# Second layer's experts: rows by token instead of by slot, routing and expert loop in one block, half of the low parts on GpSimd

## The edit

- `Scratch` of layer 1 becomes `TokenScratch`: `rows` holds the 2048 token rows in order, written by eight direct DMAs of two tiles each during attention; the clearing of the slot buffer goes. `results` holds 2048 token rows and then spare rows for slots with no token.
- `SlotTokens` works out on DVE, with 16 matmuls, which token sits in each slot. `TokenLanes` gathers a slot tile's rows by token with an indirect DMA and delivers its results by token with another, both on GpSimd. `combine` then loads results with four direct DMAs.
- Routing, splitting and the loop stand in one block. 16 pieces instead of 12 are split in attention; of the other 16, DVE makes the low part of the even ones and GpSimd that of the odd ones. The weight copies into the loop's buffers wait for all of them.

```diff
-            else:
-                feed.sync(sp, 0, 0)
-                feed.sync(sp, 0, 1)
-                for i in range(1, feed.chunks // 2):
-                    for n in range((i - 1) * clearing.strips // 7, i * clearing.strips // 7):
-                        clearing.sync(sp, n)
-                    feed.sync(sp, i, 0)
-                    feed.sync(sp, i, 1)
-                clearing.finish(sp)
+            for i in range(feed.chunks // 2):
+                feed.sync(sp, i, 0)
+                feed.sync(sp, i, 1)
+                if i >= 5:
+                    store_rows(i - 5)
+            for b in range(feed.chunks // 2 - 5, BATCH):
+                store_rows(b)
...
+    def vector_spread(self, dve, chain):          # SlotTokens
...
+        chain(dve.tensor_tensor(self.begun[:, :, :], self.firsts.unsqueeze(1).to_broadcast(shape),
+                                position.unsqueeze(2).to_broadcast(shape), ALU.is_le))
+        chain(dve.tensor_reduce(self.lane[:, :], self.begun[:, :, :], AX_X, ALU.add))
...
+        for h in range(2):
+            at = slice(half * h, half * h + half)
+            chain(dve.tensor_tensor(self.lows[:, at, :], self.lanes.unsqueeze(1).to_broadcast([P, half, P]),
+                                    self.lane[:, at].unsqueeze(2).to_broadcast([P, half, P]), ALU.is_equal))
...
+    def gather(self, pool, j):                    # TokenLanes
+        wait(pool, self.turned, j - self.AHEAD + 1)
+        pool.indirect_dma_start(out=self.rows[:, j % self.AHEAD, :], out_offset=None, in_=self.scratch.rows,
+                                in_offset=bass.IndirectOffsetOnAxis(ap=self.tokens.source[:, j:j + 1], axis=0)).then_inc(
+            self.rows_loaded[j % self.AHEAD], 16)
...
+        for j in range(self.n):
+            if j + self.AHEAD < self.n:
+                self.gather(pool, j + self.AHEAD)
+            if j >= 1:
+                deliver(j - 1)
...
+            if by_token:                          # combine, sync
+                for g in range(groups):
+                    for k in range(sort.picks):
+                        sp.dma_start(targets[k][:, per * g:per * g + per, :],
+                                     scratch.tiles_of_results(k * TILES + per * g, per)).then_inc(gathered[g], 16)
...
             @block.gpsimd                         # relu_experts
             def _(pool):
-                pool.wait_ge(sort.slots_ready, 1)
-                for t in range(TILES):
-                    scatter_rows(pool, sort.slot[0], t, chip.keep, scratch, scattered)
-                pool.wait_ge(scattered, 16 * TILES)
+                for c in range(1, slots, 2):
+                    low_part(pool, c)
+                lanes.gpsimd_first(pool)
+                for c in range(slots + 1, pieces, 2):
+                    low_part(pool, c)
+                lanes.gpsimd_loop(pool)
...
+                sort.vector_slots(dve, chain, [mask], rank_bank, count_bank)
+                tokens.vector_spread(dve, chain)
+                sort.vector_experts(dve, chain)
+                dve.sem_inc(experts_ready, 1)
+                tokens.vector_source(dve, chain, token_bank)
+                for c in range(0, pieces, 2):
+                    low_part(dve, c)
+                for q in range(slots):
+                    dve.wait_ge(w_split[q], pieces // slots)
+                dve.sem_inc(weights_ready, 1)
+                tokens.vector_target(dve, chain, token_bank)
...
-        part = 3 * width // EXPERTS
+        part = 4 * width // EXPERTS
```

More of the change, by code:

```diff
@@ L1028, in scalar_copy, with multi_head_attention @@
                        ACT.Copy).then_inc(self.copied, 1)
-def multi_head_attention(chip, given, layer, gate, norm_args, feed, clear=None, areas=()):
+def multi_head_attention(chip, given, layer, gate, norm_args, feed, store=None, areas=()):
     nc = chip.nc
@@ L1050, in multi_head_attention @@
         norm = RowNorm(st, n_bank, **norm_args(st))
-        clearing = Clearing(st, clear, 16) if clear is not None else None
         w, kT, qT, first_q = given.w, given.kT, chip.xnT, given.queries_ahead
@@ L1086, in _, with store_rows @@
         def _(sp):
-            if clearing is None:
+            if store is None:
                 feed.sync_all(sp)
-            else:
-                feed.sync(sp, 0, 0)
-                feed.sync(sp, 0, 1)
-                for i in range(1, feed.chunks // 2):
-                    for n in range((i - 1) * clearing.strips // 7, i * clearing.strips // 7):
-                        clearing.sync(sp, n)
-                    feed.sync(sp, i, 0)
-                    feed.sync(sp, i, 1)
-                clearing.finish(sp)
+                return
+            def store_rows(b):
+                if b < last_b - 1:
+                    sp.wait_ge(norm.kept, TPB * b + TPB)
+                else:
+                    sp.wait_ge(norm.kept_last, TPB * (b - last_b + 1) + TPB)
+                sp.dma_start(store.tiles_of_rows(TPB * b, TPB), chip.keep[:, TPB * b:TPB * b + TPB, :]).then_inc(
+                    store.rows_stored, 16)
+            for i in range(feed.chunks // 2):
[5 more added lines that the diff above has]
+                store_rows(b)
         @block.tensor
@@ L1339, in slower_constants @@
                 norm.vector_signs(dve)
-                if clearing is not None:
-                    clearing.vector(dve)
                 if not key_bias:
@@ L2619, with __init__, tiles_of_rows, tiles_of_results @@
 class Scratch:
[L2622 to L2625, removed]
+    def __init__(self, nc, name, rows, results):
+        self.rows = nc.dram_tensor(f"{name}_rows", [rows, DIM], F32, kind="Internal").ap()
+        self.results = nc.dram_tensor(f"{name}_results", [results, DIM], F32, kind="Internal").ap()
+class TokenScratch(Scratch):
+    def __init__(self, nc, name, picks):
+        super().__init__(nc, name, TOKENS, picks * TOKENS + slot_tiles(picks) * P)
+        self.rows_stored = nc.alloc_semaphore(name=f"{name}_rows_stored")
+    def tiles_of_rows(self, t, n):
+        return self.rows[t * P:(t + n) * P, :].rearrange("(t p) d -> p t d", p=P)
+    def tiles_of_results(self, t, n):
+        return self.results[t * P:(t + n) * P, :].rearrange("(t p) d -> p t d", p=P)
 def slot_tiles(picks):
@@ L2734, in vector_experts, with __init__, sync, tensor @@
         chain(dve.tensor_copy(self.packed_of[:, :], packed))
+class SlotTokens:
+    def __init__(self, st, big, sort, scratch):
+        self.sort, self.scratch, n = sort, scratch, sort.tiles
+        self.consts = st.sb("slot_consts", [P, P + n + 1 + TILES + 1 + n])
+        at = np.cumsum([0, P, n + 1, TILES, 1, n])
+        self.lanes, self.firsts, self.tile_rows, self.row, self.spare = (
+            self.consts[:, at[k]:at[k + 1]] for k in range(5))
+        self.begun = big.sb("slots_begun", [P, TILES, n + 1])
+        self.lows = big.sb("slot_lows", [P, TILES, P], BF16)
+        self.spread = big.sb("slot_spread", [P, TILES, 3, n], BF16)
+        self.lane = st.sb("slot_lane", [P, TILES])
+        self.token, self.place = st.sb("slot_token", [P, n]), st.sb("slot_place", [P, n])
+        self.source, self.target = (st.sb(nm, [P, n], I32) for nm in ("slot_source", "slot_target"))
+        self.loaded, self.lows_ready, self.summed = (st.sem(nm) for nm in ("slot_consts_loaded", "slot_lows_ready", "slot_summed"))
+        self.source_ready, self.target_ready = st.sem("slot_source_ready"), st.sem("slot_target_ready")
+    def sync(self, sp, a):
+        sp.dma_start(self.consts[:, :], a["slot_consts"]).then_inc(self.loaded, 16)
+    def vector_spread(self, dve, chain):
+        n, half = self.sort.tiles, TILES // 2
+        position = self.sort.position[:, :]
+        dve.wait_ge(self.loaded, 16)
+        dve.wait_ge(self.scratch.rows_stored, 16 * BATCH)
+        shape = [P, TILES, n + 1]
+        chain(dve.tensor_tensor(self.begun[:, :, :], self.firsts.unsqueeze(1).to_broadcast(shape),
+                                position.unsqueeze(2).to_broadcast(shape), ALU.is_le))
+        chain(dve.tensor_reduce(self.lane[:, :], self.begun[:, :, :], AX_X, ALU.add))
+        chain(dve.scalar_tensor_tensor(out=self.lane[:, :], in0=self.lane[:, :], scalar=-float(P), in1=position,
+                                       op0=ALU.mult, op1=ALU.add))
+        filled = self.spread[:, :, 2, :]
+        chain(dve.tensor_tensor(filled, self.begun[:, :, 0:n], self.begun[:, :, 1:n + 1], ALU.subtract))
+        chain(dve.tensor_tensor(self.spread[:, :, 0, :], filled, self.tile_rows.unsqueeze(2).to_broadcast([P, TILES, n]),
+                                ALU.mult))
+        chain(dve.tensor_scalar(self.spread[:, :, 1, :], filled, self.row, None, ALU.mult))
+        for h in range(2):
+            at = slice(half * h, half * h + half)
+            chain(dve.tensor_tensor(self.lows[:, at, :], self.lanes.unsqueeze(1).to_broadcast([P, half, P]),
```

(149 more changed lines are left out.)

1 line of the change is left out of this document (removed).

## The program it belongs to

```python
aff = x @ centroids.T
eid = argmax(aff, axis=-1)
alpha = sigmoid(sum(x * centroids[eid], axis=-1))
xln = layernorm(x) * ln_g[eid] + ln_b[eid]
for e in range(8):                      # D = 256, F = 1024
    h = relu(xln @ w1[e] + b1[e])
    ffn += onehot[:, e:e+1] * (h @ w2[e] + b2[e])
x = x + tanh(g_ffn[1]) * alpha * ffn
```

## The kernel as it stood

| what | us |
|---|---|
| median of 3 runs (lowest, highest) | 1227.03 (1226.96, 1230.46) |
| the profiled execution, its own time | 1226.66 |
| its span in the profile | 1225.0 |
| stretch 400 to 500 (attention): PE / ACT / GpSimd busy of 100 | 91.15 / 61.69 / 42.22 |
| stretch 500 to 535: PE busy of 35 | 23.92 |
| stretch 535 to 571: PE / DVE / GpSimd busy of 36, DMA share | 0.00 / 27.72 / 23.68, 0.80 |
| stretch 571 to 710 (expert loop): PE busy of 139, DMA share | 131.10, 0.69 |
| stretch 710 to 730: PE / GpSimd busy of 20 | 0.41 / 11.13 |
| GpSimd low part in attention, 128x768 (L2171), two of them | 3.27 |

### One profiled run, no edit

One profiled execution on the slowest core, in us unless ns is written; L12 is line 12 of the kernel. 1 busy time (PEld: TensorE's weight loads), 2 busy tenths in 40 slices (PEclk: granted clock), 3 DMA queues, 4 the chain that ended last, 5 costly groups with the idle time before them and its releaser, 6 DMA issues. The chain is left out here.

```text
span 1225.0 us, 25378 instructions
## 1 busy us (share of the span) xinstructions
PE 958.3 (78%) x8508; PEld 685.5 (56%) x8508; DVE 706.0 (58%) x1630; ACT 480.7 (39%) x1109; POOL 468.1 (38%) x699
## 2 busy tenths in 40 slices
PE   4888457997576999821999915889988879998998
PEld 3667236996354555621999912455556556555443
DVE  4575435553277567664555536446564464875776
ACT  2363112443122367543434305656663125453110
POOL 1373630775723254433010152566673322432200
PEclk9996768999687999855999965989999799997999
DMA  3364213995401233077777522000000100000000
GB/s 120 91 174 165 91 47 107 350 355 196 141 21 48 65 91 103 27 251 265 259 260 265 204 61 79 1 1 2 1 1 1 52 10 19 23 24 1 18 26 26
DMA packets 70820, 123.81 MB, mean 101 GB/s; under 512 B 15585, under 2 KB 41979, under 8 KB 70715
## 3 DMA queue, kind: packets, MB, share of 16 engines
q1 hardware_dynamic: 63131, 101.66, 25.1%
q0 software_dynamic: 7584, 20.72, 5.0%
HBM read 53.00 MB, written 24.64 MB: 63 GB/s over the span
## 5 line engine op out<-in xcount | busy, mean ns | idle before, releaser
L2786 PE MATMUL bank<-l0f_x_high,l_weights 128*128 128x256 bf16 x256 | 50.8, 316 | 33.3 <-issue 20.6
L3562 PE MATMUL bank<-room,xnT 128*128 128x128 bf16 x1104 | 67.4, 222 | 0.0
L3574 PE MATMUL bank<-l_weights,room 128*128 x552 | 65.1, 273 | 2.2 <-DVE room L3602 2.1
L3562 PEld LDWEIGHTS bank<-room,xnT 128*128 128x128 bf16 x1104 | 65.6, 100 | 0.3
L3195 POOL DMA_DIRECT2D l_results<-keep x23 | 12.5, 544 | 133.0 <-DVE keep L3302 133.0
L3001 PE MATMUL bank<-room,l0r_placed 128*128 128x128 bf16 x936 | 61.4, 224 | 0.0
L3001 PEld LDWEIGHTS bank<-room,l0r_placed 128*128 128x128 bf16 x936 | 58.3, 101 | 0.6
L2082 POOL TENSOR_TENSOR l2x_probs<-l2x_probs,l2x_inverse 128x333 f32<-128x333 f32 x64 | 49.1, 790 | 24.8 <-DVE l2x_inverse L1989 24.8
L3574 PEld LDWEIGHTS bank<-l_weights,room 128*128 128x128 bf16 x552 | 52.6, 98 | 9.8 <-issue 3.0
L135 PEld LDWEIGHTS bank<-gate_weights,xnT 128*128 128x128 f32 x256 | 47.9, 283 | 9.7 <-issue 7.3
L2786 PEld LDWEIGHTS bank<-l0f_x_high,l_weights 128*128 128x128 bf16 x256 | 27.9, 110 | 44.2 <-issue 32.6
(11 more groups left out here) (474 smaller groups left out, 2741.2 us busy)
## 6 DMA issues: line engine op xcount, KB each, us to landing
xnT<-l_weights SPq DMA_DIRECT2D x23, 1024.0 KB, 5.3
l0r_placed<-l_weights SPq DMA_DIRECT2D x39, 512.0 KB, 4.3
l0w_staging<-in_L_ffn_weights SPq DMA_DIRECT2D x16, 480.0 KB, 3.8
l_weights<-in_L_ffn_weights SPq DMA_DIRECT2D x16, 384.0 KB, 3.5
room<-in_L_ffn_weights SPq DMA_DIRECT2D x12, 512.0 KB
room<-l_rows SPq DMA_DIRECT2D x39, 128.0 KB, 3.9
l_results<-room POOLq DMA_DIRECT2D x39, 128.0 KB, 4.0
xnT<-in_L_ffn_weights SPq DMA_DIRECT2D x8, 512.0 KB, 7.8
```

The source lines that it names most:

```text
L2786: last = pe.matmul(self.bank[:, c, branch * width:(branch + 1) * width], self.weights[w][:, at:at + P], x[:, s, k, :], start=(i == 1), sto ...
L3562: last = pe.matmul(h_bank[u][:, m * P:(m + 1) * P], placed.parts[w][:, u, at:at + P], x[:, u, k, :], start=(s == 1), stop=(s == PARTS * KD))
L3574: last = pe.matmul(bank[:, 2 + u, 0:DIM], h[:, u, c * P:(c + 1) * P], expert_part(split[:, w, :, :], e, KD * hidden_width + c * DIM, DIM), ...
```

## Timing with the edit

New time over old: 1.0038, so close to no change.

The kernel took 1229.99 us (median of 42 runs) against 1225.55 us (median of 42 runs) for the kernel before: a ratio of 1.0038, with a 95% interval of 1.0028 to 1.0048. By the ratio it is slower by 4.7 us; the medians lie 4.4 us apart. The profiled execution took 1229.3 us, its span is 1227.6 us.

The account below looks back on a forecast made before the run. Attention and the expert loop were taken as bound by PE, so time could move only where PE stands idle: 1227.0 - 6.5 (before the loop) - 8 (after it) + 1 (attention) = 1213.5 us, range 1206 to 1221.

Parts of the forecast that it names:

- GpSimd's share of the low parts: Before the loop: eight pieces remain, not twelve, with 2.2 us for a low part on GpSimd; copy out at about 565.
- a saving of 6.5 us up to the first expert product: Before the loop: reloads begin near 547.5, the first up-product starts near 571 instead of 577.91, 6.5 us saved.
- PE's loop: Expert loop: bound by PE for 131 of 139 us, and the change leaves PE's work there alone.
- The strongest way to slower: Loop: GpSimd's gathers and deliveries compete with DVE for descriptors and arrive late; 0.7 us a turn, 16 us, ending at 1229.5.
- After the loop: First add some 9 us after the last store, then 5 us a group on DVE; last add 23 instead of 31: 8 us saved.
- The forecast's own sum: After the loop: first add some 9 us after the store, DVE's 5 us a group, last add 23 us after it.
- The end of attention: Attention: four more pieces add about 4.5 us to ACT and 9 us to GpSimd, mostly under PE; 1 us cost.

Follow-up runs that it names:

- The six edited kernels: Edits of the changed kernel: constants first; GpSimd after routing; both; direct rows; all low parts on DVE; the same, constants first. Ratios to before: 1.0017, 1.0073, 1.0000, 0.9989, 0.9999, 0.9962.

## Afterwards

### Why the prediction was wrong

The forecast was 1213.5 us, 13.5 us faster; the kernel became 4.7 us slower. By stages of the two traces the miss is 17.0 us: 10.7 before the expert loop, 3.2 in it, 2.0 after it, 1.2 in attention. The steps in turn:

**GpSimd's share of the low parts was taken for free: this is the step that failed.** The forecast split the low parts of the weights between DVE and GpSimd as if both engines worked side by side. It charged 2.2 us for one low part on GpSimd (right: 2.12 us alone), expected reloads of weights 18 us after the routing began (they began 27.6 us after it) and a saving of 6.5 us up to the first expert product (it came 4.2 us later). But GpSimd's low parts do not run beside DVE's operations that read two tiles from SBUF, nor beside the casts and scalings there that the traces show: each waits for the other's instruction to end. A multiplication of 128 elements a partition took 1.86 us instead of 0.29, and where both engines made low parts, two on DVE took 6.25 us instead of 2.36. This is the main cause of the outcome: with GpSimd's eight low parts given back to DVE and nothing else changed, the stretch from routing to the first expert product fell from 52.8 to 46.4 us, and the kernel stood at 0.9999 of before instead of 1.0038. On whole times that is 4.8 us (1.0038 - 0.9999, of 1226), which agrees with 6.4 us within the intervals (0.0010 and 0.0014 either way). Of the 6.4 us, 3.6 lie in the routing, where two operations had been held up by 3.4 us. The other 2.8 lie in the split, where the changed kernel ended with a low part of 2.65 us on GpSimd and the edited one with parts of 1.2 us on DVE; how much of these 2.8 is holding each other up and how much is GpSimd's slower work was not separated. A sign of it stood in the trace of the kernel before: seven indirect transfers that GpSimd issued while DVE made low parts took 1.96 or 1.97 us to issue, the first two, ahead of the low parts, 1.10 and 0.96.

**The order of loads was not looked at.** The constants of the sort moved behind four weight pieces of 512 KB, and DVE waited 5.7 us for them. Put first again, alone, they brought 3.4 us; together with all low parts on DVE the stretch became 41.5 us, 7.1 us less than before, and the kernel took 0.9962 of the time before (0.9945 to 0.9980). So fewer pieces, no scatter and one block bring about what the forecast saved there (6.5 us), but only in a kernel that makes all low parts on DVE. That it comes so close is in part luck: the copy went out 36.8 us after the routing began, where some 35.7 had been reckoned (1.75 us from piece to piece, not 1.5), and the first product followed 4.7 us later, not 5.9. The forecast left out what the same change lays in the way: 11.3 us in those two points.

**PE's loop was expected to stay as it was; it took 3.2 us more.** With the gathers and deliveries made direct transfers of the same size, in the same order, it took 132.7 us again (before 132.5, changed 135.7). The strongest way to slower that was named, late transfers in the loop, was thus there in kind but not in size (0.14 us a turn, not 0.7), and not by that path: the rows came in time, and what came late was each expert's constants, loaded by another queue and asked for little more than 3 us before their use. That the indirect transfers delay them is what the trace suggests; how they do so, whether it is their being indirect or the scattered rows, and whether the gather or the delivery does it, was not tried.

**After the loop 8 us were expected, 6.0 came.** The adds do run at DVE's pace: 13.5 us from first to last instead of 18.9. But the first add was forecast 9 us after the last result's store; it came 11.2 us after it (729.25 - 718.01), since 7.1 us pass between the last delivery's issue and the first load of results, where 3 to 4 us had been counted for its landing. With direct deliveries it was still 6.7 us; what fills it stays open. The forecast's own sum is off by 1 us too: 9 us and three groups of 5 make 24, not 23.

**The end of attention was charged 1 us and cost 2.2.** Some 1.2 us are GpSimd's: its last pair of low parts there takes 4.24 instead of 3.27 us, for wider pieces, and the small norm operations of the last batches, on the same engine, start that much later (8.42 instead of 7.23 us after the last projection). The other 1.0 us is PE's: behind the longer pause its granted clock is at the lower level (0.50, that is 1.2 GHz) where it had been 0.72, and eight matmuls take 3.62 us instead of 2.67. The six edited kernels have the same 2.2 us (35.97 to 36.01 us for the stretch, 33.82 before), but none of them changes anything there, so this is read from the traces and not tested.

### What to carry to other kernels

Half of an elementwise job moved to GpSimd was no saving here, because DVE read two operands from SBUF at the same time: look in the timeline for small DVE operations that end exactly where a GpSimd instruction ends, and price the sum of both engines, not the larger. When loads are put in a new order, ask of each one who waits for it first; some 200 KB of constants behind 2 MB of weights stopped the engine on the critical path. A transfer that is asked for only as long before its use as it takes to land has no room for a slower kind of neighbour, even if its own queue is unchanged.

### What the runs showed of the hardware

- DVE and GpSimd took turns. Beside a 2.12 us low part of GpSimd, a DVE multiplication with both inputs in SBUF took 1.86 us (0.29 alone), a cast of 16 elements a partition 2.04 us (0.17 alone), a scaling of 8 elements 1.90 us (0.17 alone), while an addition with one input in PSUM kept its 0.29 us and a reduction its 0.55 us. The Trainium skill, "SBUF — State Buffer", section "Who interferes with whom", states this as an exclusive lock on a pair of ports that the two engines share, held for the whole instruction. It is taken by DVE instructions with two SBUF inputs against a GpSimd instruction that reads SBUF, and by casts and scalings that enter a mode which uses both ports; reductions are free of it on this chip. The times agree with each of these; the mode itself is not in the trace.
- The stall went both ways: GpSimd's two low parts took 5.18 us beside DVE's (2 x 2.12 alone), and the issue of an indirect transfer on GpSimd took up to 1.97 us beside DVE's low parts, 0.95 us without them. Four direct ones beside the same low parts took 0.58 us each, so they were not held up.
- An indirect transfer of 128 rows took GpSimd 0.97 us to issue, a direct one 0.54 us. With 46 of them made direct, and their rows lying together, the loop of 23 turns became 3.0 us shorter.
- The granted clock of TensorE was 0.50 in the 2 us from 14 us after the last projection in the changed kernel, where PE had stood idle for 1.22 and 2.78 us just before, and 0.72 in the kernel before, where only the second of the two pauses is seen (2.79 us); eight matmuls took 3.62 and 2.67 us.
